# Attention stacks through memory: twelve stores and three loads become six and two, with zero blocks kept in memory

**Profiler page.** The page is one execution under the profiler, slowest core; times in us unless marked ns, Lnnn a source line. Parts: engine busy times, 40 slices in busy tenths (PEclk is TensorE's granted clock), DMA queues, the critical chain, the costliest instruction groups (busy, mean ns, idle before and its releaser), DMA issues.

```text
span 983.3 us, 26839 instructions
## 1 busy us (share of the span) xinstructions
PE 885.0 (90%) x7436; PEld 537.8 (55%) x7436; DVE 738.0 (75%) x1890; ACT 662.1 (67%) x1398; POOL 561.2 (57%) x835
## 2 busy tenths in 40 slices
PE   1378999999898899899999999999999999999983
PEld 0134554555455455466666666666666666666552
DVE  4187989899888887687788778778778778778532
ACT  0217787778767667677777777777777777776750
POOL 7656666666642434347647656656656656655454
PEclk9978999999999999899999999999999999999995
DMA  4833333333235335445546545646546546544120
GB/s 142 298 96 104 97 100 94 105 82 103 83 88 138 89 100 161 118 140 174 166 138 175 165 132 178 166 132 179 164 132 179 164 134 179 160 129 143 48 82 11
DMA packets 158708, 129.47 MB, mean 132 GB/s; under 512 B 15620, under 2 KB 142724, under 8 KB 158612
## 3 DMA queue, kind: packets, MB, share of 16 engines
q1 hardware_dynamic: 154580, 126.87, 45.5%
q10 hardware_dynamic: 4032, 1.58, 0.6%
HBM read 87.70 MB, written 40.68 MB: 131 GB/s over the span
## 4 chain that ended last, share of the span: by engine, by line
PE 71%; DVE 10%; issue 6%; ACT 5%; POOL 3%; DMA 2%; SPq 2%; ACTq 1%; DVEq 1%; POOLq 0%
PE ps_c L931 17%; PE ps_t L947 15%; PE ps_s L959 13%; PE ps_f L1054 6%; PE ps_f L1048 6%; PE ps_m L1033 3%; PE ps_p L999 3%; DVE nmax L834 3%; PE ps_p L1009 2%; ACT prob L648 2%; PE ps_m L977 2%; SPq L454 1%; DVE xn L778 1%; DVE xh L778 1%; ACT qk L709 1%
## 5 line engine op out<-in xcount | busy, mean ns | idle before, releaser
L834 DVE TENSOR_REDUCE nmax<-ps_s 128x2 f32<-128x512 f32 x768 | 513.2, 678 | 154.7 <-PE ps_s L959 149.6
L648 ACT ACTIVATE prob<-ps_t 128x512 f32<-128x512 f32 x768 | 444.9, 599 | 207.7 <-PE ps_t L947 197.7
L959 PE MATMUL ps_s<-kst,qst 96*128 96x256 bf16 x1536 | 301.8, 279 | 14.1 <-DVE nmax L834 8.7
L947 PE MATMUL ps_t<-qst,kst 100*128 100x512 bf16 x768 | 295.7, 386 | 7.1 <-ACT prob L648 5.0
L959 PEld LDWEIGHTS ps_s<-kst,qst 96*128 96x128 bf16 x1536 | 141.8, 99 | 146.2 <-DVE nmax L834 48.9
L931 PE MATMUL ps_c<-prob,vx 128*32 128x256 f32 x3072 | 207.3, 388 | 0.0
L947 PEld LDWEIGHTS ps_t<-qst,kst 100*128 100x128 bf16 x768 | 74.4, 97 | 106.6 <-issue 51.1
L931 PEld LDWEIGHTS ps_c<-prob,vx 128*32 128x32 f32 x3072 | 81.2, 109 | 69.4 <-issue 28.7
L547 POOL TENSOR_TENSOR rem<-qk,parts 128x512 f32<-128x512 f32 x48 | 55.5, 1157 | 97.7 <-ACT parts L710 97.7
L1048 PE MATMUL ps_f<-y1T,wp 128*128 128x256 f32 x256 | 68.2, 390 | 2.5 <-ACT hid L685 1.9
L723 ACT ACTIVATE csb<-ps_c 128x512 f32<-128x512 f32 x96 | 57.5, 599 | 18.3 <-PE ps_c L931 17.8
(11 more groups left out here) (131 smaller groups left out, 1140.7 us busy)
## 6 DMA issues: line engine op xcount, KB each, us to landing
parts_s<-parts SPq DMA_DIRECT2D x576, 64.0 KB, 2.1
wp<-wp_d SPq DMA_DIRECT2D x32, 579.0 KB, 3.9
qst<-parts_s SPq DMA_DIRECT2D x96, 192.0 KB, 3.6
kst<-parts_s SPq DMA_DIRECT2D x48, 384.0 KB, 4.4
rows<-row_d SPq DMA_DIRECT2D x32, 384.0 KB, 4.4
wq<-wq_d SPq DMA_DIRECT2D x32, 193.0 KB, 2.3
mod<-mod_s SPq DMA_DIRECT2D x16, 384.0 KB, 7.2
bv<-row_d SPq DMA_DIRECT2D x32, 64.0 KB, 3.2
```

Source lines behind the costliest of these rows:

```text
L648: a.activation(prob[:, c % 8], ps_t[c % 2][:], ACT.Exp, scale=SCALE).then_inc(s_exp, 1)
L834: ve.tensor_reduce(nmax[:, (m if c >= LAG else m + 1) % 2, t, 2 * r:2 * r + 2], ps_s[c % 2][:].rearrange("p (h k) -> p h k", h=2), AX.X, A ...
L947: te.matmul(ps_t[c % 2][:], kst[m][0:KROWS, r, t * P:(t + 1) * P], qst[m][0:KROWS, r].rearrange("p o s -> p (o s)"), start=True, stop=True ...
L959: last = te.matmul(ps_s[c % 2][:, o * S:(o + 1) * S], qst[i][0:MROW, r, o, t * P:(t + 1) * P], kst[i][0:MROW, r], start=True, stop=True)
```

**Old kernel.**

- three timed runs: 983.93 us median (982.86 to 986.18)
- span of the profiled execution: 983.3 us, granted TensorE clock 0.973 of full speed
- busy: TensorE 90%, VectorE 75%, ScalarE 67%, GpSimd 57%
- chain that ended last: TensorE 71%, VectorE 10%, issue 6%, ScalarE 5%, DMA 2%, SyncE's queue 2%
- stack stores: 576 of 64 KB
- stack loads: 96 of q at 192 KB, 48 of k at 384 KB
- SyncE's DMA queue: 154580 packets, 126.87 MB, 45.5% of the 16 engines' time

**Reference program.**

```python
mod = (_silu(c) @ wmod).reshape(16, 6, 1, -1)
sa, ca, ga, sb, cb, gb = (mod[:, i] for i in range(6))     # ga, gb: kept at least 0.25 from zero
h = _layernorm(x) * (1 + ca) + sa
x = x + ga * attn(h)            # layernorm, qkv, softmax(q k / sqrt(8)) v, out, + h
h = _layernorm(x) * (1 + cb) + sb
# gate_logits = h.mean(axis=1) @ gate_w.T + gate_b; softmax weights of the top 2 of 4 experts
# expert e: x = LN(h + attn_e(h)); LN(x + relu(x W1 + b1) W2 + b2)
x = x + gb * sum_over_top2(weight * expert_e(h))
```

**Modification.** The channels of the projection are reordered to (channel, head of the pair, pair), so that one store takes both heads: one for each part of q, copied by a broadcast read into as many slots as need it, and one for each run of k's slots. In `q_s` each lane holds 16 blocks of q with a block of zeros behind each, so a load at two offsets brings both heads' rows with their zeros in one transfer of 8 KB for a row. The zeros are written once, from a tile that VectorE clears, by one store of 1.6 MB on ScalarE's queue; the clearing of `qst` goes. The maximum rows pass through the same memory, with one load for two.

```diff
@@ -44,10 +44,10 @@
 FB = F // P
 EPS = 1e-5
 SCALE = float(HD) ** -0.5
-SLOTS = [(0, 0), (0, 1), (0, 2), (1, 0), (1, 1), (2, 0)]
+RUNS = [(0, 3), (1, 2), (2, 1)]
+SLOTS = sum(n for _, n in RUNS)
 PARTS = 3
-HROWS = len(SLOTS) * HD
-MROW = 2 * HROWS
+MROW = 2 * SLOTS * HD
 KROWS = MROW + 4
 CH = NT * PAIRS
 TWO_ONES = 0x3F803F80
@@ -59,7 +59,10 @@
 MOD_ROWS = (0, 1), (1, 4), (4, B)
 GG = B // 2
 RING = 4
-STORES = 2 * len(SLOTS)
+STORES = 2 * len(RUNS)
+LANE = 2 * PAIRS * 2 * S
+SECOND = (2 * PAIRS - 1) * S
+QLANES = SLOTS * HD
 WQC = 3 * D + 2
 WPC = D + F + F + FB + 2
 R_BV, R_OB, R_N1W, R_N1B, R_L2B, R_N2W, R_N2B = range(7)
@@ -220,8 +223,8 @@
 
         mod_s = nc.dram_tensor("mod_s", [B, 6 * D], F32, kind="Internal").ap()
 
-        parts_s = nc.dram_tensor("parts_s", [2, 2, MROW, PAIRS, S], BF16, kind="Internal").ap()
-        mrow_s = nc.dram_tensor("mrow_s", [2, 2, PAIRS, S], BF16, kind="Internal").ap()
+        q_s = nc.dram_tensor("q_s", [2 * QLANES + 2, LANE], BF16, kind="Internal").ap()
+        k_s = nc.dram_tensor("k_s", [2, MROW, PAIRS * S], BF16, kind="Internal").ap()
         pick_s = nc.dram_tensor("pick_s", [1, UF], U32, kind="Internal").ap()
 
 
@@ -325,7 +328,9 @@
         s_modst = sem("s_modst")
         s_mod = [sem(f"s_mod{i}") for i in range(len(MOD_ROWS))]
         s_const = sem("s_const")
-        s_clear = [sem(f"s_clear{i}") for i in range(2)]
+        s_ones = sem("s_ones")
+        s_cleared = sem("s_cleared")
+        s_zero = sem("s_zero")
         s_csig = sem("s_csig")
         s_sil = sem("s_sil")
         s_modp = sem("s_modp")
@@ -390,6 +395,10 @@
         c_dve = sem("c_dve")
         c_pool = sem("c_pool")
 
+        def wide_rows(lane, count):
+
+            return bass.AP(q_s.tensor, lane * LANE, [[LANE, count], [SECOND, 2], [1, LANE // 2]])
+
         block = ctx.enter_context(nc.Block())
 
         @block.sync
@@ -443,16 +452,19 @@
                 sp.dma_start(rows[:, i].rearrange("p r d -> p (r d)"),
                              row_d[bass.ds(e, 1), D:].broadcast_to([P, 6 * D])).then_inc(s_wp, 16)
 
-            parts_v = parts[:].rearrange("p n w a s -> p n (w a) s")
-
-            def store(a, n, lo, hi):
-
-                for block in range(lo, hi):
-                    odd, i = divmod(block, len(SLOTS))
-                    first, second = SLOTS[i][0], PARTS + SLOTS[i][1]
-                    row = HROWS * odd + HD * i
-                    sp.dma_start(parts_s[n, :, row:row + HD].rearrange("w d r s -> (d r) w s"),
-                                 parts_v[P // 2 * odd:P // 2 * (odd + 1), n, first:second + 1:second - first]).then_inc(s_store, 16)
+            def store(n, which):
+
+                slot = 0
+                for a, count in RUNS:
+                    if which == 0:
+                        lanes = q_s[n * QLANES + slot * HD:n * QLANES + (slot + count) * HD]
+                        sp.dma_start(lanes.rearrange("(i d) (k e s) -> (d k) i e s", d=HD, e=2, s=S)[:, :, 0],
+                                     parts[:, n, 0, a].rearrange("p s -> p () s").broadcast_to([P, count, S])).then_inc(s_store, 16)
+                    else:
+                        lanes = k_s[n, 2 * HD * slot:2 * HD * (slot + count)]
+                        sp.dma_start(lanes.rearrange("(i l) (r s) -> (l r) i s", l=2 * HD, s=S),
+                                     parts[:, n, 1, 0:count]).then_inc(s_store, 16)
+                    slot += count
 
             def body(f):
                 u, m = f.u, f.m
@@ -460,25 +472,23 @@
                 if f.stack:
                     sp.wait_ge(s_parts, a + 1)
                     alone(sp)
-                    ge(sp, s_stack, 48 * (a - 1))
-                    store(a, n, 0, 4)
+                    ge(sp, s_stack, 32 * (a - 1))
+                    if isinstance(u, int) and a == 0:
+                        sp.wait_ge(s_zero, 16)
+                    store(n, 0)
                 if f.post == 'f':
                     load_wp(u - 1 - UA, (m + 1) % 2, (m + 3) % RING)
                 if f.stack:
-                    store(a, n, 4, STORES)
+                    store(n, 1)
                 if f.ahead == 'f':
                     load_wq(u + 5 - UA, (m + 1) % 2)
                 if f.stack:
                     ge(sp, s_T, CH * (a - RING + 1))
                     alone(sp)
-                    if isinstance(u, int) and u <= 0:
-                        sp.wait_ge(s_clear[min(a, 1)], max(a, 1))
                     sp.wait_ge(s_store, 16 * STORES * (a + 1))
                     i = (m + 3) % RING
-                    for odd in range(2):
-                        rows_o = slice(HROWS * odd, HROWS * (odd + 1))
-                        sp.dma_start(qst[i][rows_o, :, odd, :], parts_s[n, 0, rows_o]).then_inc(s_stack, 16)
-                    sp.dma_start(kst[i][0:MROW], parts_s[n, 1]).then_inc(s_stack, 16)
+                    sp.dma_start(qst[i][0:MROW].rearrange("p r o s -> p (r o s)"), wide_rows(n * QLANES, QLANES)).then_inc(s_stack, 16)
+                    sp.dma_start(kst[i][0:MROW].rearrange("p r s -> p (r s)"), k_s[n]).then_inc(s_stack, 16)
                 if f.tail == 'f' and f.ts == 1:
                     sp.wait_ge(s_fin, u - 2 - UA)
                     sp.dma_start(ov[:, bass.ds(f.tb, 1)].rearrange("p b t d -> p (b t) d"), y[:]).then_inc(s_y, 16)
@@ -511,10 +521,9 @@
             ch.link(g.memset(vx[:], 0.0))
             g.memset(vx[:, :, :, :, HD:HD + 1], 1.0).then_inc(s_const, 1)
             pool.wait_ge(s_const, 4)
-            for i in range(1, RING):
-                ch.link(g.memset(qst[i][:].bitcast(U32), 0))
-                g.memset(kst[i][MROW:P].bitcast(U32), TWO_ONES).then_inc(s_clear[1], 1)
-                pool.wait_ge(s_clear[1], i)
+            for i in range(RING):
+                g.memset(kst[i][MROW:P].bitcast(U32), TWO_ONES).then_inc(s_ones, 1)
+                pool.wait_ge(s_ones, i + 1)
 
             def bc(row):
                 return row.rearrange("p d -> p () d").broadcast_to([P, NT, D]) if len(row.shape) == 2 else row
@@ -634,6 +643,10 @@
         def _(act):
             a = nc.scalar
             ch = Chain(act, c_act)
+            zeros = parts[:].rearrange("p n w a s -> p (n w a s)")[:, 0:2 * LANE * (QLANES + 1) // (7 * P)]
+            act.wait_ge(s_cleared, 1)
+            act.dma_start(q_s.rearrange("l n -> (l n)").rearrange("(p i n) -> p i n", p=P, i=7),
+                          zeros.rearrange("p n -> p () n").broadcast_to([P, 7, zeros.shape[1]])).then_inc(s_zero, 16)
             act.wait_ge(s_c, 32)
             a.activation(csig[:, 0], cT[:], ACT.Exp, scale=-1.0).then_inc(s_csig, 1)
 
@@ -660,13 +673,11 @@
                     if due(f.maxrow, "max store", c):
 
                         act.wait_ge(s_mrow, q + 1)
-                        ge(act, s_mld, 32 * q)
-                        act.dma_start(mrow_s.rearrange("i o r s -> (i o r) s"), mrow[:]).then_inc(s_mst, 16)
+                        ge(act, s_mld, 16 * q)
+                        act.dma_start(q_s[2 * QLANES:].rearrange("i (k e s) -> (i k) e s", e=2, s=S)[:, 0], mrow[:]).then_inc(s_mst, 16)
                     if due(f.maxrow, "max load", c):
                         act.wait_ge(s_mst, 16 * (q + 1))
-                        for odd in range(2):
-                            i = MROW + 2 * odd
-                            act.dma_start(qst[(m + 1) % RING][i:i + 2, :, odd, :], mrow_s[:, odd]).then_inc(s_mld, 16)
+                        act.dma_start(qst[(m + 1) % RING][MROW:KROWS].rearrange("p r o s -> p (r o s)"), wide_rows(2 * QLANES, 2)).then_inc(s_mld, 16)
                     if due(f.post, "context 1", c):
                         context(w, 1)
                     if f.ffn == 'f' and due(f.ffn, "x out", c):
@@ -699,6 +710,8 @@
 
                             if i == 0:
                                 act.wait_ge(s_qkp, p + 1)
+                                if isinstance(u, int) and p == 0:
+                                    act.wait_ge(s_zero, 16)
                                 ge(act, s_parts, p)
                                 ge(act, s_store, 16 * STORES * (p - 1))
                             if f.prep == 'a':
@@ -737,8 +750,7 @@
 
             ve.memset(lg[:], -3.0e38).then_inc(s_sil, 1)
 
-            ve.memset(qst[0][:].bitcast(U32), 0)
-            ve.memset(kst[0][MROW:P].bitcast(U32), TWO_ONES).then_inc(s_clear[0], 1)
+            ve.memset(parts[:].rearrange("p n w a s -> p (n w a s)")[:, 0:2 * LANE * (QLANES + 1) // (7 * P)].bitcast(U32), 0).then_inc(s_cleared, 1)
             dve.wait_ge(s_csig, 1)
             ch.link(ve.tensor_scalar(csig[:, 1], csig[:, 0], 1.0, None, ALU.add))
             ch.link(ve.reciprocal(csig[:, 2], csig[:, 1]))
@@ -941,7 +953,9 @@
 
                         n = CH * u + c
                         if c == 0:
-                            pe.wait_ge(s_mld, 32 * (u + 1))
+                            pe.wait_ge(s_mld, 16 * (u + 1))
```

(6 more changed lines are left out.)

**Outcome.** Change in run time: +2.6%.

The changed kernel takes 1009.93 us (median of four runs, 1009.11 to 1013.26) against 984.12 us: a ratio of 1.026, with an interval of 1.024 to 1.029. It is slower by 26 us, where 978.4 us was forecast.

The account below looks back on a forecast made before the run. TensorE's matmuls bound the steady state, SyncE's store issue the start. Saving 9 us over two items, less about 1 us each and 1 to 2 us for zeros, left about 5.5 us: 978.4 us, range 973.5 to 983.5.

Parts of the forecast that it names:

- Later items gain nothing: Items after the start: no gain forecast, because their stacks are loaded before TensorE asks for them.
- SyncE's issue is the limit at the start; 4.5 us less for each item: At the start: six stores fewer, some 0.65 us apart, and one load issue fewer save about 4.5 us per item.
- the first two items: At the start: these pass one after the other through preparation, stores, loads and first maxima; 9 us saved for both.
- About 1 us given back for the larger loads: Each item at the start: larger stores leave more bytes behind the last issue, and q load reads 768 KB, not 384.
- The zeros of 1.6 MB: At the start: they share the transfers with the first weight load of 3.81 us, costing 1 to 2 us.
- the way to the slower side: Zeros, some 16 us, hold up the modulation chain by 8 us or more: about 987 us; slower by over 0.3%: 0.07.

**Why the prediction was wrong.**

The forecast was 978.4 us, 5.5 us less than before; measured were 1009.9 us, 26 us more.

The main cause: each item's q load doubled from 384 to 768 KB with its zeros, and with only six stores ahead of it it now went out, in most of the attention steps, just ahead of the small store of an earlier item's maximum row (16 KB, issued by ScalarE), which shares the 16 DMA engines. In an attention step that store took 5.8 us where it had taken 1.9 us. ScalarE, which stands in order until it has landed, waited 23.6 us for it in items 2 to 18, and TensorE's projection waited for ScalarE: 20.5 us in place of 3.1. Items 2 to 18 took 333.7 us in place of 310.0: TensorE was idle 15.8 us longer, and its matmuls took 7.9 us longer, at a mean granted clock of 0.95 in place of 0.98. The rest of the kernel took what it took before. With the zeros left out of the load, for which q came in two loads again and the clearing of the q stacks was put back, and all else of the change in its place, the kernel took 983.7 us against 983.5 us before.

Point by point:

- **"Later items gain nothing" was read as "later items lose nothing".** This is the step that turned the sign: the forecast put the effect on all items behind the start at nothing, because their stacks are loaded before TensorE asks for them. That reason was true: in the whole run TensorE's matmuls waited 4.2 us for k stacks before and 4.9 us after, all of it at the start. But the loads share the DMA engines with transfers that have less time, the store and the load of the maximum row on ScalarE's queue. The forecast weighed the doubled load only by its own landing at the start. What an earlier end of the stores would make the loads collide with was not asked.
- **Size and place both enter.** Early and large is 1009.9 us; early without the zeros 983.7 us; large, at the old place behind the maximum load, 993.4 us, where the k stack comes too late for the maxima. Held back only until the store had landed, the loads delayed the maximum row's load instead, and the kernel took 1005.3 us. With half of each q row, the other half left out, it took 987.6 us; with all of the bytes in packets of 1 KB 1002.4 us. So small packets do not make the larger load harmless: the store still landed 4.0 to 5.7 us after its issue; how the cost is divided between bytes and packet size stays open, as the first run halves both and the second also issues the maximum row's load twice.
- **ScalarE's order makes a late store dear.** With ScalarE coming to the load of the maximum row, and so to its wait for the store, in slot 13 of a step's 16 and not in slot 11, the store landed as late as in the changed kernel, and the kernel took 991.8 us. The expert steps were as long after the change, 18.52 us, as ahead of it. There the load has slot 13 already; but in nearly all of them the stack loads also went out 0.2 to 1.2 us behind the store and not ahead of it, and it landed within 4.1 us.
- **"SyncE's issue is the limit at the start; 4.5 us less for each item".** The issue of stores and loads did shrink, by 4.1 us for the first item. But it was hidden behind the DMA engines: they were 91% busy, with the rows of the modulation among others, while the twelve stores were issued and landed, and 92% with six. From the first store to the first maxima it took 16.2 us in place of 15.0 us. The chain of waits before the change named the issue there; that the landing behind it might grow could have been asked of the DMA share of that window. Nor was it "the first two items": the stores that stand on that chain a second time, at 64.5 us, are the third item's. Their loads went out 4.4 us after the first of these stores in place of 10.9 us, and there the load and the store of a maximum row, 6.4 and 5.9 us on the chain, landed late behind such loads. So item 2 starts at 109.5 us in both kernels.
- **"About 1 us given back for the larger loads".** Mis-sized: for the first item it was 5.4 us. The k load behind the doubled q load took 6.41 us to land in place of 4.21 us, and the last store 5.26 us in place of 2.07 us.
- **The zeros of 1.6 MB.** The store that writes them once was feared as the way to the slower side, and 1 to 2 us were given for it; it did next to nothing: the first weight load took 4.13 us in place of 3.81 us. The slower side came by another way than the one named.

The Trainium skill, "DMA: Bandwidth & Descriptors", section "Issuing engines are not separate DMA queues", says that transfers of the scalar and sync queues run on the same 16 engines and interleave. The traces agree that they share them: the 16 KB store of ScalarE's queue took 5.8 us behind SyncE's 1152 KB. The same page of the Trainium skill, section "Queues, rings and completion order", has an engine drain a whole group of descriptors, typically 9 to 17, from one queue before it turns to the next. A load of 96 rows leaves 6 to each of 16 engines (an estimate), less than one such turn. The trace agrees only in part. In the step that took 5.8 us the store's first packet moved 4.7 us after its issue, when all 96 rows of the q load and 85 of the 96 of the k load had begun. But in five other steps it moved after 2.8 us, when 39 to 41 of the q rows had begun, and the last of its 32 packets after 4.5 to 5.2 us. What decides between the two stays open.

**What to carry to other kernels.**

A merged transfer that ends sooner moves whatever is issued behind it; ask what now goes out at the same moment, and which small transfer on another queue has least time to spare. Bytes added to a load that is itself in time are not free while an engine stands in order for such a small transfer. And before an issue is counted as a gain, read the DMA share of its window: here it was nine tenths, and fewer issues moved the wait to the landing.

**What the runs showed of the hardware that was not expected.**

A clear on GpSimd held up VectorE. In the kernel before, three clears of `qst` ran on GpSimd while VectorE prepared the modulation; in its timeline a VectorE operation of 16x256 ended only when the clear beside it did:

```profile
11.84 1.83 POOL L515 MEMSET qst<- 128x2048 uint32 x1
11.96 1.86 DVE L756 TENSOR_SCALAR csb<-csb 16x256 f32<-16x256 f32 x1
```

The same operation after, with no clear beside it that late:

```profile
10.72 0.28 DVE L768 TENSOR_SCALAR csb<-csb 16x256 f32<-16x256 f32 x1
```

It took 1.86 us and then 0.28 us, and the store of the modulation went out at 11.93 us in place of 14.74 us. With the clears put back, in the run whose q load leaves the zeros out, the operation took 1.86 us again and the store went out at 14.72 us. So the change did bring 2.8 us at the start, by a way that the forecast had not counted. The first maxima began only 1.6 us earlier, and the late load and store of the maximum row took back the rest: item 2 starts at 109.5 us in both. The Trainium skill, "SBUF — State Buffer", section "SBUF: two separate sides", has the two engines share a pair of ports as an exclusive lock, which a VectorE operation in a two-port mode and one of GpSimd hold for the whole instruction. The trace agrees, with the VectorE operation ending 0.15 us after the clear; in which mode it ran no row shows.
